# Latent keys' product of the next tile on two column halves of TensorE, copied out in two parts

## What was changed

The product of 64 output rows by 512 tokens was one matmul per pass, with the 64 latent rows on partitions 0 to 63 of the bank. Now each pass is two matmuls of 256 tokens: the first half of the tokens goes to partitions 0 to 63 of the bank, the second half to partitions 64 to 127, both in columns 0 to 255. Two ScalarE copies of 64x256 bring the halves to their places in `kf`, whose layout stays as it was. Both the product ahead of the loop and the seven in the loop are changed.

```diff
-            nc.scalar.activation(kf[0:KVC, 0, :], kvP[0:KVC, :], ACT.Copy).then_inc(s_kf, 1)
+            kv_copy(nc, kf[:, 0, :], kvP).then_inc(s_kf, 1)
...
 def kv_product(nc, dst, late, tile):
...
         for i, (u, z) in enumerate(PASSES):
-            last = nc.tensor.matmul(dst[0:KVC, :], w[u], x[z], start=(c == 0 and i == 0), stop=(c == CC - 1 and i == 2))
+            for half in range(2):
+                last = nc.tensor.matmul(dst[half * KVC:(half + 1) * KVC, 0:HT], w[u], x[z][:, half * HT:(half + 1) * HT],
+                                        start=(c == 0 and i == 0), stop=(c == CC - 1 and i == 2))
     return last
+
+
+def kv_copy(nc, dst, src):
+
+    for half in range(2):
+        last = nc.scalar.activation(dst[0:KVC, half * HT:(half + 1) * HT], src[half * KVC:(half + 1) * KVC, 0:HT], ACT.Copy)
+    return last
...
                 elif kind == "kv":
                     wait(act, s_s, HP * (tile - 1))
-                    last = nc.scalar.activation(kf[0:KVC, tile % 2, :], oP[0:KVC, :], ACT.Copy)
+                    last = kv_copy(nc, kf[:, tile % 2, :], oP)
```

## The program it belongs to

```python
kv_c = kv @ W_kvc                     # latent keys: 4096 tokens x 64
q_c = q @ W_dq
q_nope = (q_c @ W_uq)...
k_nope = (kv_c @ W_uk)...
v = (kv_c @ W_uv)...
k_rope = _rope(kv_c @ W_kr, lk)
scores = (q_nope . k_nope + q_rope . k_rope) * scale
attn = softmax(where(good, scores, NEG))
out = (attn @ v) @ W_o
```

## The kernel as it stood

| what | value |
|---|---|
| time, median of 3 runs | 1541.66 us (1538.03 to 1543.57) |
| profiled execution | 1538.94 us, span 1537.0 us |
| TensorE busy (matmul) | 1407.7 us, 92% of the span |
| the other engines busy | VectorE 78%, ScalarE 82%, GpSimd 80% |
| loop of cross-attention, 1125 to 1165 us | of 40 us: TensorE 38.14, VectorE 34.59, ScalarE 37.82, GpSimd 35.08; granted clock 1.00 |

### One profiled run, no edit

The page is one execution under the profiler, slowest core; times in us unless marked ns, Lnnn a source line. Parts: engine busy times, 40 slices in busy tenths (PEclk is TensorE's granted clock), DMA queues, the critical chain, the costliest instruction groups (busy, mean ns, idle before and its releaser), DMA issues. The chain is left out here.

```text
span 1537.0 us, 53907 instructions
## 1 busy us (share of the span) xinstructions
PE 1407.7 (92%) x19782; PEld 1053.3 (69%) x19986; DVE 1196.7 (78%) x2828; ACT 1259.5 (82%) x4038; POOL 1230.3 (80%) x1196
## 2 busy tenths in 40 slices
PE   5998999999999999999999998679999999975997
PEld 3666777777777777777777776446777676763665
DVE  4877787777777777777777778588889888955997
ACT  5876888888888888888888886378999999994776
POOL 5899888888888888888888886358888888852555
PEclk9999999999999999999999999699999999997999
DMA  7700000000000000000000000054334333320011
GB/s 235 181 14 16 3 17 16 3 16 17 4 15 16 6 13 17 10 9 17 14 5 16 3 3 3 4 177 113 109 96 111 108 96 96 96 70 9 15 42 56
DMA packets 58370, 71.66 MB, mean 47 GB/s; under 512 B 14560, under 2 KB 42528, under 8 KB 58112
## 3 DMA queue, kind: packets, MB, share of 16 engines
q1 hardware_dynamic: 58112, 68.22, 15.3%
HBM read 29.39 MB, written 4.19 MB: 22 GB/s over the span
## 5 line engine op out<-in xcount | busy, mean ns | idle before, releaser
L440 DVE SCALAR_TENSOR_TENSOR X<-projP,r,X 128x256 f32<-128x256 f32 x512 | 211.3, 476 | 3.2 <-PE projP L257 3.2
L237 PEld LDWEIGHTS svP<-W,xT 128*128 128x128 bf16 x3072 | 182.3, 98 | 30.3 <-issue 0.2
L503 POOL TENSOR_TENSOR y_sql<-y_sq 128x512 bf16<-128x512 f32 x128 | 133.0, 1039 | 79.5 <-ACT y_sq L324 79.1
L237 PE MATMUL svP<-W,xT 128*128 128x128 bf16 x3072 | 192.4, 219 | 0.0
L208 PE MATMUL qkssP<-xT,W 128*128 128x512 bf16 x641 | 161.8, 383 | 33.3 <-issue 20.2
L208 PE MATMUL kP<-xT,W 128*128 128x512 bf16 x768 | 188.2, 381 | 0.0
L257 PE MATMUL projP<-W,y 128*128 128x256 bf16 x1024 | 178.9, 277 | 3.3 <-POOL yl L503 3.2
L339 ACT ACTIVATE probs<-scores,ntop 128x64 f32<-128x64 f32 x512 | 170.5, 339 | 2.1 <-DVE ntop L430 2.1
L1069 ACT ACTIVATE x_probs<-xsP,x_ntop 128x64 f32<-128x64 f32 x512 | 152.2, 326 | 22.9 <-DVE x_ntop L1143 22.3
L793 POOL TENSOR_TENSOR qhl<-qh 128x1024 bf16<-128x1024 f32 x64 | 121.2, 1893 | 44.4 <-issue 37.5
L503 POOL TENSOR_TENSOR k_sql<-k_sq 128x512 bf16<-128x512 f32 x128 | 133.1, 1040 | 22.0 <-ACT k_sq L344 21.4
(11 more groups left out here) (252 smaller groups left out, 4914.1 us busy)
## 6 DMA issues: line engine op xcount, KB each, us to landing
x_turned<-x_turn SPq DMA_DIRECT2D x128, 128.0 KB, 2.0
oB<-oA SPq DMA_DIRECT2D x256, 64.0 KB, 2.0
w_stage<-in_wqkvp SPq DMA_DIRECT2D x16, 512.0 KB, 3.2
x_stage<-in_xT SPq DMA_DIRECT2D x8, 512.0 KB, 4.0
X<-in_x SPq DMA_DIRECT2D x1, 4096.0 KB, 16.9
x_stage<-in_ctxT SPq DMA_DIRECT2D x8, 512.0 KB, 4.7
out<-X SPq DMA_DIRECT2D x7, 512.0 KB, 2.9
okv<-in_L_xattn_W_o SPq DMA_DIRECT2D x1, 2048.0 KB, 11.8
```

What stands on the lines that cost most here:

```text
L237: last = nc.tensor.matmul(svP[:, b * D:(b + 1) * D], xT[:, u, c, t * TILE + b * P:t * TILE + (b + 1) * P], weight(parity, z, 2, c), start= ...
L440: last = nc.vector.scalar_tensor_tensor(acc, projP[:, b * C:(b + 1) * C], r[:, PB + b:PB + b + 1], acc, ALU.mult, ALU.add)
L503: return nc.gpsimd.tensor_tensor(dst[:, :], src[:, :], high(src, slice(None), 0, TILE), ALU.subtract)
```

## A guess before measuring

The prediction took TensorE to set the time in the product's slot, with ScalarE having 0.68 us to spare. Eight tiles at 0.41 us took 3.3 us off 1541.66, giving 1538.4 us, between 1534.0 and 1542.5 in 8 cases of 10.

## On the chip

New time over old: 0.9977, so close to no change.

| | before | after |
|---|---|---|
| time, median of 20 runs each | 1539.55 us (1533.38 to 1543.57) | 1535.63 us (1531.71 to 1541.52) |
| ratio, 95% interval | | 0.9977 (0.9968 to 0.9986) |
| profiled execution, span | 1538.94 us, 1537.0 us | 1534.90 us, 1532.9 us |

The change makes the kernel 0.23% faster, about 3.5 us, with an interval of about 2 to 5 us. (The median of 1541.66 us shown ahead of the prediction was that of the first three runs; over 20 it is 1539.55.) Single executions of one kernel spread over some 10 us, so single traces are compared here by stretches and not by their ends.

What follows compares the result with a forecast made beforehand.

Steps and rivals of the forecast that it cites:

- the sum: Whole kernel: 8 x 0.41 us, the loop's seven tiles and the first ahead of it, 3.3 us off, about 0.2%.
- The overlap of the halves: Cross-attention's latent-key product on TensorE: six overlapping pairs at about 0.12 us each, saving 0.6 us per tile.
- The scores' start: Loop slot with the product: scores wait for the queries' low parts, done at 1146.61, so come up to 0.5 us earlier.
- The copy: ScalarE behind the product: two copies cost 0.27 us more, eating into 0.68 us idle; exponentials start 0.41 us earlier.
- cap: Loop slot with the product: at most 0.5 us for how much earlier scores can come, set by the queries' low parts.
- The count of tiles: Cross-attention: seven tiles in the loop and the first ahead of it counted alike, eight times 0.41 us.
- The eighth product: First tile's product ahead of the loop: counted like those in the loop, 0.41 us saved.
- The other side: Cross-attention's product: halves do not overlap, each copy costs 0.59 us, 4.7 us more, 1546.4 us; slower by over 0.3%: 0.08.

## Looking back

### Why the sum came out nearly right while a step of it failed

**The cause.** The kernel became 0.23% faster (ratio 0.9977, 0.9968 to 0.9986, about 3.5 us) because six 512-column matmuls on 64 output rows became six overlapping pairs of 256 columns, at a place where the next step waits for TensorE. In the loop the slot with the product (the time from the start of one maximum on VectorE to the next) went from 6.45 to 5.82 us. With the whole product computed twice the slot went to 7.82 us and the kernel became 0.61% slower; with the halves computed twice it was back at 6.48 us and at a ratio of 1.0001.

**The overlap of the halves.** The prediction took the spacing of the pairs from self-attention, which has the same form, and put it at about 0.12 us, though the two rows that it named start 0.14 us apart. It measured 0.12 (sixth start less first, 1143.84 - 1143.25, by five), against 0.23 for the whole matmuls. The Trainium skill, TensorEngine Tiling (Array Packing), section Key Properties, says that tiles work independently of one another and can load weights and multiply in parallel, and its table in Theoretical Speedup gives up to 2x for a dimension of 64 or less; this trace agrees, with 0.12 us per pair for 0.23.

**The scores' start.** This step failed. The prediction let the scores come at most 0.5 us sooner, as it had them wait for the low parts of the queries that GpSimd was making beside the product, until 1146.61 us in the kernel before. They came 0.65 us sooner, counted from the product's start (0.80 us after it, 1.45 before), all that TensorE saved. Those low parts belong to the next slot's scores: by count over the loop, this slot's maximum is the 26th, and the 26th low parts had ended at 1141.61 us before and at 1139.15 after, some 5 us ahead of need. There was no cap, and TensorE alone set the scores' start. The sum did not suffer, as the 0.41 us that entered it came from ScalarE and lay below the supposed 0.5.

**The copy.** The prediction let a second copy eat into the 0.68 us for which ScalarE waited ahead of the exponentials, at an estimated price of 0.27 us, so that they would start 0.41 us sooner. The mechanism was right and the price too high. One copy held ScalarE for 0.49 us and the two for 0.67, so 0.18 more; the exponentials start 6.68 us after the maximum before them where it was 7.18, which is 0.50 sooner, and 0.68 - 0.18 is 0.50. So in the changed kernel ScalarE sets the exponentials of this slot and no longer TensorE: with the halves and a single copy they start another 0.14 us sooner. What the prediction did not see is where that is paid. The slot with the product gains what TensorE saves, 0.63 us, with one copy or two; the late exponentials lengthen the slots behind, 5.50 us for 5.42 in the next one and 6.27 for 6.21 in the one after. Net of it a tile gains 0.63 - 0.08 - 0.06 = 0.49 us. In the last tile with a product ScalarE has no layer norm behind the copy and waited 1.17 us before; there 0.65 us are gained, and the slots behind differ by 0.02 us at most. The price of 0.18 is not that of one more instruction as such. With the product whole and both copies reading partitions 0 to 63 the pair cost 0.05 us more than one copy.

**The count of tiles.** The forecast was eight times the same 0.41 us. In the loop it is six tiles, not seven: in the first one the pipeline is filling and its slot stays at 4.47 us. The other six brought 3.0 us in the trace (ninth to last maximum, 313.8 to 310.8 us), close to the forecast 2.9 for seven. The eighth product, ahead of the loop, was counted at 0.41 us and gave 1.6 up to the first exponential: there the clock that TensorE is granted is 0.50, the lower of its two levels, and a pair starts every 0.21 us where a wide matmul took 0.42, so that 2.66 us from the product's start to TensorE's next work became 1.42. The other 0.3 us up to the first exponential were not followed. By the trace this term missed by most; with the halves ahead of the loop alone the kernel took 1536.74 us, a ratio of 0.9991 (0.9977 to 1.0006), which does not tell whether all of it reaches the end.

**The sum.** Forecast were 3.3 us; by stretches of the trace 3.0 + 1.6 = 4.6; by the times 3.5 with an interval of about 2 to 5. That the forecast gain sits so close to the median is partly luck: a copy priced too high and a product ahead of the loop worth more than was counted stood against one tile too many, and the spread of executions is larger than the difference. The forecast time, 1538.4 us, was 2.8 above the measured 1535.63, of which 2.1 come from the median of three runs that it started from (1541.66, where 20 runs gave 1539.55).

In the profiled execution 1.1 us went the other way in the loop's first tile, where the granted clock fell. The stretch from 8 to 12 us behind the first maximum, in the kernel before and then after (length, then busy time and count of TensorE, its weight load, VectorE, ScalarE and GpSimd, the granted clock, the share of the DMA and GB/s):

```profile
1016.40:1020.40 4.00, 3.69 (x36) 1.99 (x35) 1.87 (x4) 3.67 (x19) 3.26 (x3) 1.00 0.76 251
```

```profile
1013.91:1017.91 4.00, 3.80 (x31) 2.24 (x32) 2.23 (x5) 3.16 (x14) 3.75 (x3) 0.57 0.59 196
```

In the two stretches of 4 us ahead of this one TensorE had been busy for 2.25 and 2.21 us after; it had been just as long in the kernel with halves in the loop alone, where the clock stayed at 1.00 through the whole first tile. The clock also fell there, later in the tile, in two kernels whose product in the loop was done once and whole (to 0.74 and 0.50), and their first tiles took 42.7 and 43.6 us, where it was 41.7 before. So the fall is not put down to the change. A part of the loss may be the change's all the same: in the three kernels with the halves in the loop and two copies the slot behind the first tile's product took 4.83 to 5.34 us, in the other five 4.46 to 4.55.

**The other side.** The forecast's way to a slower kernel, halves that don't overlap with copies that cost as much as the whole one, did not happen: the pairs start 0.12 us apart and the second copy adds 0.18 us.

### What to carry to other kernels

A product with at most 64 output rows can be worth splitting along its moving side, onto the two halves of the bank's partitions. Here that brought the step from one pass to the next from 0.23 to 0.12 us at the full clock and from 0.42 to 0.21 at half of it, at the price of one more copy. Ask two things first: does the next engine wait for TensorE just behind this product (the idle time of 1.26 us ahead of the maximum, put down to TensorE, said so), and how much idle time has the engine that gets the extra copy? Once that is used up, what TensorE still saves is paid back in the slots behind. Before a cap is read from a producer that ends close by, count which of its outputs the consumer really needs. Price an added instruction by the step from one start to the next, in the form in which it will run. When the times spread more than the gain, double the disputed work, compare slots instead of ends, and set executions of equal granted clock against each other.

### What the runs showed of the hardware that was not expected

- A ScalarE copy of 64x256 from PSUM takes 380 ns and one of 64x512 takes 592. Two of the first from partitions 0 to 63 and then 64 to 127 start 0.39 us apart, so they don't overlap, and hold the engine 0.67 us. Two that both read partitions 0 to 63 start 0.28 us apart and hold it 0.54, and one of 64x512 holds it 0.49. The two copies of the query product, which read the two halves of the partitions in the same way, start 0.62 us apart and last 0.59 each. Why isn't shown.
- Nearly all slots of the loop from the second tile on repeat to some 0.05 us in traces with the same loop. The traces differ in the first tile of the loop, which took 41.7 to 43.6 us, and in when cross-attention began, between 973.9 and 979.0 us in the eight traces (the kernels before and after, and six made from them), with the same code up to there. Executions of the same kernel with a lower mean granted clock are longer: by some 0.7 us of span for 0.001 of clock, over all executions whose clock is listed.
